# Maxima by pairs of heads in two row groups, and score matmuls in four column groups, in a sparse attention kernel

### What does this kernel compute?

```python
def psa(f, qw, qb, kw, kb, vw, vb, ow, ob):      # f: [B,N,C], 4 heads, d = 32
    k = int(N * SPARSE_RATIO)                     # 0.6
    Q = ...; K = ...; V = ...                     # each B,4,N,32
    scores = jnp.einsum('bhnd,bhmd->bhnm', Q, K) / jnp.sqrt(jnp.float32(d))
    _, idx = jax.lax.top_k(scores.mean(axis=2), k)
    sV = jnp.take_along_axis(V, idx[..., None], axis=2)
    ss = jnp.take_along_axis(scores, idx[:, :, None, :], axis=3)
    aw = jax.nn.softmax(ss, axis=-1)
    o = jnp.einsum('bhnk,bhkd->bhnd', aw, sV)
    return o.transpose(0, 2, 1, 3).reshape(B, N, C) @ ow + ob
```

### Which lines change?

Three things. A second copy of the keys' high parts, `K_heads`, holds head hd on partitions 32 hd to 32 hd + 31, as the queries' high parts already lie. Maxima are computed for two heads at a time from the high parts alone, with 32 rows of the array each, one head into work bank 6 and one into bank 7, after one wait for all work banks; the items of the agenda are pairs of heads now, half as many. The scores of a tile are issued as four matmuls of 32 keys each, in place of one of 128 keys. The wait for a round's stacked queries goes from the maxima to the round's first scores.

```diff
 def max_items(r):
-    return sum(PARTS[n][0].QT * len(PARTS[n][0].key_blocks) * HEADS for n in ROUND_PARTS[r])
+    return sum(PARTS[n][0].QT * len(PARTS[n][0].key_blocks) * HEADS // 2 for n in ROUND_PARTS[r])
...
+            K_heads = [sl(f"K_heads{s.side}", [128, B, s.KW], F16) for s in SCALES]
...
+                    act.activation(K_heads[s.index][DH * hd:DH * hd + DH, b, :], K[s.index][0:DH, b, hd, :], ACT.Copy)
                     act.activation(K[s.index][DH:2 * DH, b, hd, :], K[s.index][0:DH, b, hd, :], ACT.Copy
                                    ).then_inc(copies_made, 1)
...
+            def await_queries(r):
+
+                pe.wait_ge(q_stack_in[r % Q_RING], q_loads[r % Q_RING].step(16 * QUERY_DMAS * len(ROUND_PARTS[r])))
+
             def maxima(r):
 
-                pe.wait_ge(q_stack_in[r % Q_RING], q_loads[r % Q_RING].step(16 * QUERY_DMAS * len(ROUND_PARTS[r])))
                 for n in ROUND_PARTS[r]:
-                    s, b = PARTS[n][0:2]
+                    s, b, c = PARTS[n][0:3]
+                    at = token(s, b, c)
                     for qt in range(s.QT):
                         for k0, size in s.key_blocks:
-                            for hd in range(HEADS):
-                                full(pe.matmul(bank()[0:s.P, 0:size],
-                                               queries(n)[0:3 * DH, hd, qt * s.P:(qt + 1) * s.P],
-                                               K[s.index][0:3 * DH, b, hd, k0:k0 + size], start=True, stop=True))
+                            for pair in range(2):
+
+                                pe.wait_ge(work_free, work.at)
+                                for hd in (2 * pair, 2 * pair + 1):
+                                    rows = slice(DH * hd, DH * hd + DH)
+                                    full(pe.matmul(ps[0:s.P, 6 + work.at % 2, 0:size],
+                                                   q_high[rows, at + qt * s.P:at + (qt + 1) * s.P],
+                                                   K_heads[s.index][rows, b, k0:k0 + size], start=True, stop=True))
                                 yield
...
                     if (pair, kt) == (0, 0):
 
+                        if m in ROUND_STEP:
+                            await_queries(PARTS[n][3])
...
                         hd = 2 * pair + j
-                        mm = pe.matmul(ps[0:rows, 2 * slot + j, 0:s.QC],
-                                       K[s.index][0:3 * DH + 2, b, hd, kt * 128:kt * 128 + rows],
-                                       queries(n)[0:3 * DH + 2, hd, :], start=True, stop=True)
+                        for a in range(0, rows, 32):
+                            mm = pe.matmul(ps[a:a + 32, 2 * slot + j, 0:s.QC],
+                                           K[s.index][0:3 * DH + 2, b, hd, kt * 128 + a:kt * 128 + a + 32],
+                                           queries(n)[0:3 * DH + 2, hd, :], start=True, stop=True)
                     mm.then_inc(scores_ready, 1)
...
                             for hd in range(HEADS):
                                 free(dve.tensor_reduce(max_parts[0:s.P, place_, hd * s.QT + qt, k:k + 1],
                                                        bank()[0:s.P, 0:size], AX, ALU.max))
-                                yield
+                                if hd % 2:
+                                    yield
```

### What does the profiler show before the change?

How to read it: one execution, slowest core, us unless ns; L and a number is a source line. 1 busy time by engine, 2 the same in 40 slices (tenths; PEclk the granted TensorE clock), 3 DMA queues, 4 the chain that set the end, 5 groups by cost and what they waited for, 6 DMA issues and landing times. The chain is left out here.

```text
span 2776.8 us, 44515 instructions; the slowest of 8 cores (2767.1 to 2776.8 us)
## 1 busy us (share of the span) xinstructions
PE 2468.5 (89%) x17455; PEld 1048.7 (38%) x17455; DVE 1796.6 (65%) x3754; ACT 1237.5 (45%) x1726; POOL 314.6 (11%) x335
## 2 busy tenths in 40 slices
PE   2998799999999887999999997889999997679799
PEld 0654223322236442322222444323322224334598
DVE  7367777777724686777776156877777742664764
ACT  0244356656643442656566335436656660202122
POOL 1241100000003310000000033100000000014100
PEclk9556799999985587999999756989999998779999
DMA  2000000000000000000000000000000002100132
GB/s 74 1 1 1 16 13 14 8 10 10 6 1 1 1 10 11 13 10 12 10 9 3 1 1 1 13 11 14 10 9 10 10 1 64 43 1 1 43 99 62
DMA packets 51122, 43.48 MB, mean 16 GB/s; under 512 B 19703, under 2 KB 45562, under 8 KB 50362
## 3 DMA queue, kind: packets, MB, share of 16 engines
q1 hardware_dynamic: 48898, 39.01, 5.3%
q10 hardware_dynamic: 2016, 1.64, 0.2%
HBM read 26.06 MB, written 0.29 MB: 9 GB/s over the span
## 5 line engine op out<-in xcount | busy, mean ns | idle before, releaser
L672 ACT ACTIVATE step_room<-ps,factors 128x768 f32<-128x768 f32 (+2 forms) x876 | 770.8, 882 | 629.2 <-PE ps L961 625.3
L1469 DVE TENSOR_REDUCE max_parts<-ps 128x1 f32<-128x512 f32 (+3 forms) x1488 | 850.8, 606 | 294.0 <-PE ps L922 285.3
L978 PE MATMUL ps<-step_room,V 128*32 128x384 f32 (+4 forms) x3504 | 722.4, 491 | 12.7 <-ACT step_room L672 7.4
L982 PE MATMUL ps<-step_room,ones 128*32 128x384 f32 (+4 forms) x3504 | 722.4, 491 | 0.0
L922 PE MATMUL ps<-K,kv_big 96*128 96x512 f16 (+3 forms) x1488 | 543.1, 372 | 46.6 <-DVE max_parts L1469 20.2
L961 PE MATMUL ps<-kv_big,K 98*128 98x384 f16 (+2 forms) x1752 | 425.5, 324 | 11.3 <-DMA kv_big<-shift 11.3
L922 PEld LDWEIGHTS ps<-K,kv_big 96*128 96x128 f16 (+2 forms) x1488 | 145.7, 100 | 570.5 <-DVE max_parts L1469 455.0
L978 PEld LDWEIGHTS ps<-step_room,V 128*32 128x32 f32 (+3 forms) x3504 | 127.0, 108 | 285.1 <-issue 205.3
L961 PEld LDWEIGHTS ps<-kv_big,K 98*128 98x128 f16 (+2 forms) x1752 | 164.5, 103 | 183.5 <-issue 99.8
L1458 DVE TENSOR_SCALAR step_room<-places,place 72x128 f16<-72x128 f16 (+12 forms) x624 | 201.7, 379 | 25.5 <-PE ps L901 23.2
L576 POOL TENSOR_TENSOR O<-O,sums 128x384 f32<-128x384 f32 (+2 forms) x54 | 48.4, 896 | 1465.2 <-DVE sums L1500 1465.2
(11 more groups left out here) (283 smaller groups left out, 2559.4 us busy)
## 6 DMA issues: line engine op xcount, KB each, us to landing
kv_big<-q_high SPq DMA_DIRECT2D x288, 24.0 KB, 1.8
filt<-in_phi SPq DMA_DIRECT2D x64, 108.0 KB, 2.6
m_in<-in_m_plus SPq DMA_DIRECT2D x16, 256.0 KB, 3.0
m_in<-in_m_minus SPq DMA_DIRECT2D x16, 256.0 KB, 3.4
kv_big<-q_low SPq DMA_DIRECT2D x144, 24.0 KB, 1.8
x<-in_x SPq DMA_DIRECT2D x2, 1152.0 KB, 10.8
up_w<-in_up SPq DMA_DIRECT2D x1, 2304.0 KB
kv_big<-q_high SPq DMA_DIRECT2D x96, 18.0 KB, 1.8
```

Source lines behind the costliest of these rows:

```text
L672: act.activation(probs[0:rows, slot, :, 0:s.QC], ps[0:rows, 2 * slot:2 * slot + 2, 0:s.QC], ACT.Exp, scale=factors[0:rows, 2:3]).then_inc( ...
L978: pe.matmul(ps[DH * j:DH * (j + 1), 4 + pair, 0:s.QC], V[s.index][0:rows, b, kt, hd * DH:(hd + 1) * DH], probs[0:rows, slot, j, 0:s.QC], s ...
L982: mm = pe.matmul(ps[64 + DH * j:64 + DH * (j + 1), 4 + pair, 0:s.QC], ones[0:rows, 0:DH], probs[0:rows, slot, j, 0:s.QC], start=kt == 0, s ...
L1469: free(dve.tensor_reduce(max_parts[0:s.P, place_, hd * s.QT + qt, k:k + 1], bank()[0:s.P, 0:size], AX, ALU.max))
```

### How fast was the old version?

| | before |
|---|---|
| median of 3 runs | 2779.39 us |
| span of the profiled execution (slowest core, core 5) | 2776.8 us |
| spans of the 8 cores | 2767.1 to 2776.8 us |
| PE, DVE, ACT busy over the span | 89%, 65%, 45% |
| PE busy in 400 to 500, 500 to 600, 600 to 700 us | 97.40, 97.07, 97.48 us |
| DVE busy in the same stretches | 76.79, 74.43, 74.35 us |
| granted clock in the same stretches | 1.00 |
| L1469 reductions, all | 1488, 850.8 us |
| L922 matmuls, all | 1488, 543.1 us |
| L672 exponentials (one per step), all | 876, 770.8 us |

### What was predicted before the run?

The prediction took TensorE to bound the attention stretches (97 to 98% busy), VectorE second. Rounds, first maxima and extra copy, less the last round's gain, summed to about plus 35 us: 2812 us, range 2745 to 2885.

### Faster or slower?

The kernel now needs 4.3% more time.

The changed kernel takes 2897.82 us (median of 4 runs, 2893.67 to 2915.48) against 2778.2 us before, beside it on the same chip: a ratio of 1.0432, 95% interval 1.0385 to 1.0479. It is slower by 120 us. All ratios here compare undisturbed runs; beside them stands the span of each kernel's profiled execution on its slowest core, 2776.8 us before and 2897.3 us after.

What follows compares the result with a forecast made beforehand.

Steps and rivals of the forecast that it cites:

- The lockstep: Attention steps with maxima: waiting for both work banks makes a pair of 512 keys take 1.82 us (0.43 + 1.29 + 0.10).
- a step of the change by itself: Attention steps: halved slots for maxima on TensorE and fewer array shape changes would bring a step to some 1.3 to 1.4 us.
- the rounds stay near where they are, 0 to 40 us in all: Attention rounds: lockstep plus other VectorE work gives 35 us a round, about as now; up to 3% longer, 0 to 40 us.
- The first maxima: Start of each of three layers: 36 reductions go from 23.25 us to about 31 us, plus 8 us a layer.
- The last round: End of each layer's attention, with no maxima beside it: gives back about 5 us a layer.
- The extra copy of the keys: Extra copy per head in each layer: adds 1 to 2 us a layer.
- drops changes of array shape around the scores: TensorE in attention steps: fewer shape changes, with halved slots for maxima, bring a step to some 1.3 to 1.4 us.
- The rival forecast: Attention: lockstep hides behind steps without maxima, 876 steps lose 0.2 us each, 2600 us; faster by over 2% had chance 0.14.

### Why was the prediction wrong?

**Main cause.** TensorE waits until both work banks are free before it issues a pair of maxima, the matmuls of two heads. Without this one wait the changed kernel takes 1.009 times the time before in place of 1.043, so it carries some 94 us of the 120. Added to the kernel before, with the order by pairs that it belongs to and with all matmuls as they were, it makes that kernel 1.043 times as long.

**The lockstep was seen, and its period was nearly right.** Lockstep means that TensorE waits for both reductions and VectorE for the next pair. The prediction gave 1.82 us for a step with a pair of 512 keys; the trace has 1.77 us, 1.29 us of reductions and 0.48 us in which VectorE waits for the matmul. It gave 1.3 to 1.4 us for a step of the change by itself. With the wait gone, pairs of 512 keys start 1.44 and 1.73 us apart, and the ten rounds (a round is one chunk of queries, 22 steps or more) behind the first take 388.3 us a layer, against 395.2 us before, 11 us of them at 1.2 GHz. So 291.8 us of maxima in place of 543.1 us bought little. While the wait stood they bought nothing: with whole scores, those rounds took 419.5 us with 32-row and 418.4 us with 96-row maxima.

**The step that failed: "the rounds stay near where they are, 0 to 40 us in all".** They took 76 us more, where the sum used about 20. The term was mis-sized in two places. First, it took all rounds at full clock. The granted clock is 0.50 as a layer's steps begin, and 39 us of the first round pass at that level in place of 6 us. That round goes from 44.3 to 56.3 us in each layer, 36 us in all, and no term of the sum stood for it. Second, rounds 1 to 10 cost 13.5 us more a layer, 40 us in all, at the very end of what was allowed. Here too the clock was not full: it falls to 1.2 GHz again some 240 to 295 us behind the first step, for 15.9 us a layer (10 to 24), in every layer on all 8 cores, and never in the kernel before. What these 16 us cost was not measured. An estimate from the first round, where 28 us more at 1.2 GHz went with 5.4 us more time (against the kernel with 96-row maxima and the same wait) and 33 us more with 10.0 us (the kernel without the wait against before), is 3 to 5 us a layer. The rest is the lockstep, less what shorter maxima and column groups saved beside it: with the pairs, their wait and 96-row maxima in the kernel before, the same rounds took 23 us more a layer with 0.3 us at 1.2 GHz.

**What the low clock comes from.** Not from TensorE's idleness in the first maxima, those ahead of a layer's first step: with those as before, the clock was still low for 38 us of the first round. Not from the wait: without it 39 us, with TensorE 98 to 100% busy from 350 to 390 us. Not from the score matmuls: whole, 41 us. With maxima of 96 rows in place of 32, and the same wait, 11 us, and the round took 50.9 us. The later falls go the same way: 11 to 17 us a layer in the four kernels with 32-row maxima, 0 to 1.3 us in the four with 96 rows. So the low clock goes with the 32-row maxima. These differ from the others in two things, the rows and that two of them run side by side, and no run tells the two apart. The wait and the column groups play a smaller part: each added to the kernel before, they made it some 13 and 18 us of the first round, in place of 6. The Trainium skill, TensorE: Matmul & The Clock Gate, "What's actually happening", says that "the default state is throttled, and activity releases the throttle"; this case agrees in that the clock is at 0.50 as the steps begin; yet in the kernel without the wait 40 us at 98 to 100% busy by the trace did not bring it to 1.00. The two causes overlap in the first round: the pairs and their wait with 96 rows already made it 51.8 us.

**The other terms.** The first maxima were forecast at 8 us more a layer and took 9.2 us more, since at half the clock a pair takes 1.99 us. The last round was to give back 5 us a layer and gave 2 us. The extra copy of the keys was to cost 1 to 2 us a layer. Its four large copies take 1.37 us each (32x1408, on ScalarE), 5.5 us a layer, and the gap from a layer's last exponential to the next layer's first reduction grew by 5 us: it is 251 to 253 us in all five kernels that have the copy and 247 to 248 us in the three that don't.

**The gain on TensorE.** The prediction said that the change drops changes of array shape around the scores. A step has as many as before, two: they stood on both sides of the values, and now stand on both sides of the pair of maxima. Column groups drop one only against whole scores beside 32-row maxima, and there they save 33 to 41 us. Alone, beside 96-row maxima, they made the kernel 1.041 times as long, since maxima and scores no longer share a shape: a maximum is followed by the scores after 0.32 us in place of 0.23 us, the scores by a maximum after 0.44 us in place of 0.33 us, and a step takes 1.87 us in place of 1.65 us. The Trainium skill, TensorEngine Tiling (Array Packing), "Key Properties", has it that a change of tiling mode, unlike a change of tile, drains the engine; the rows agree, with 0.09 to 0.11 us each.

**The rival forecast** (2600 us, the lockstep hidden behind steps without maxima) had little room: 18 of 22 steps carry a pair, and even without the wait the kernel took 2801.8 us.

### What carries over to other kernels?

Before two items, here the maxima of two heads, are joined to run side by side, look at the buffers between them and their consumer. If one wait now covers all of them, the double buffer is gone, and the period becomes the consumer's work plus one full handshake, however cheap the producer got: here 1.29 + 0.48 us against 1.65 us. With 32-row or with 96-row matmuls the period was the same 1.77 us. Waiting per item, each for its own bank, took 94 us away; some pairs then still start together (0.43 us for both), in others the second waits (0.71 us). Then read the granted clock of every stretch, of the rounds in the middle too, and do not take the clock of the old kernel for the new one.

### What did the runs show of the hardware?

- TensorE can be 98 to 100% busy by the trace for 40 us and be granted 1.2 GHz throughout (350 to 390 us of the kernel without the pair's wait), while a kernel with 7.9 to 9.4 us of work in each 10 us gets 2.4 GHz within some 15 us of its first step (the one with 96-row maxima and the pair's wait). In the kernels with 32-row maxima 38 to 41 us of a layer's first round passed at 1.2 GHz, on average; in those with 96 rows, 6 to 18 us.
- The clock can fall to 1.2 GHz in the midst of dense work: in the changed kernel TensorE was 92% busy at 1.00 in 583 to 593 us, and 0.66 and 0.51 were granted in 593 to 603 and 613 to 623 us. The four kernels with 32-row maxima spent 11 to 17 us a layer so, those with 96 rows 0 to 1.3 us.
- Two matmuls of 32 rows and 512 columns in different row groups start together and end within 0.39 us at full clock, the time of one; two of 96 rows take 0.60 us (2194.76 us, the kernel before with pairs and their wait).
- Four column groups of 32 keys cost no issue time that shows: eight matmuls of 384 columns take 0.51 us from first start to last end, where two of 128 keys took 0.49 us, and the values follow them after 0.34 us.
